# A relu in PSUM on ScalarE, against a maximum with minus the bias in VectorE's running sum

**Profile.** The page is one execution under the profiler, slowest core; times in us unless marked ns, Lnnn a source line. Parts: engine busy times, 40 slices in busy tenths (PEclk is TensorE's granted clock), DMA queues, the critical chain, the costliest instruction groups (busy, mean ns, idle before and its releaser), DMA issues.

```text
span 2203.3 us, 24806 instructions
## 1 busy us (share of the span) xinstructions
PE 2137.9 (97%) x8428; PEld 1436.0 (65%) x8428; DVE 1888.2 (86%) x1950; ACT 1586.0 (72%) x1816; POOL 1875.6 (85%) x1052
## 2 busy tenths in 40 slices
PE   0999999999999999999999999999999999999999
PEld 0566666666666666666666666666666666666665
DVE  2889899889998899888898889988898888998882
ACT  1776777777776777767777777777777778777663
POOL 7888898898998899888898889889898887777772
PEclk9999999999999999999999999999999999999999
DMA  3667767677666776677766686677776676666662
GB/s 80 161 148 168 182 150 154 144 187 168 150 150 151 181 169 150 148 164 167 165 151 147 167 189 143 150 155 175 169 160 145 149 184 162 146 142 144 151 140 55
DMA packets 113200, 339.33 MB, mean 154 GB/s; under 512 B 22641, under 2 KB 23409, under 8 KB 110130
## 3 DMA queue, kind: packets, MB, share of 16 engines
q0 software_dynamic: 47360, 226.53, 51.4%
q1 hardware_dynamic: 65714, 111.22, 15.7%
HBM read 11.56 MB, written 0.00 MB: 5 GB/s over the span
## 4 chain that ended last, share of the span: by engine, by line
PE 95%; POOL 1%; DMA 1%; DVE 1%; issue 1%; ACT 1%; SPq 0%
PE misc L405 20%; PE acc L414 20%; PE acc L422 20%; PE acc L415 20%; PE ybank L400 5%; PE acc L480 5%; POOL emb L289 1%; PE misc L466 1%; PE misc L488 1%; PE misc L458 1%; PE ybank L380 1%; DMA xr<-xr 1%; DVE raw L643 1%; PE misc L380 0%; ACT xr L563 0%
## 5 line engine op out<-in xcount | busy, mean ns | idle before, releaser
L313 POOL TENSOR_TENSOR low<-raw,high 128x1024 fp32r<-128x1024 f32 (+1 forms) x512 | 1424.2, 2785 | 149.1 <-PE acc L422 114.9
L558 ACT CAST high<-raw 128x1024 fp32r<-128x1024 f32 (+1 forms) x512 | 565.4, 1152 | 311.9 <-DVE raw L643 307.1
L643 DVE TENSOR_TENSOR raw<-ybank,xr 128x1024 f32<-128x1024 f32 (+1 forms) x512 | 671.9, 1353 | 21.1 <-DMA xr<-xr 9.5
L414 PE MATMUL acc<-high,w2h 128*128 128x512 f32 x1152 | 516.4, 448 | 0.0
L405 PE MATMUL misc<-whole,w1t 128*128 128x512 f32 x1024 | 484.0, 595 | 0.0
L643 DVE TENSOR_TENSOR sums<-ybank,xr 128x1536 f32<-128x1536 f32 x256 | 447.4, 1748 | 9.5 <-DMA minus<-sums 8.3
L415 PE MATMUL acc<-high,w2l 128*128 128x512 f32 x1152 | 454.3, 394 | 0.0
L556 ACT ACTIVATE minus<-sums 128x1536 fp32r<-128x1536 f32 x256 | 381.4, 1490 | 3.6 <-PE acc L422 0.5
L647 DVE TENSOR_TENSOR whole<-ybank,bsb 128x512 f32<-128x512 f32 x512 | 328.7, 683 | 54.3 <-ACT bsb L576 51.4
L422 PE MATMUL acc<-low,w2h 128*128 128x512 f32 x1152 | 354.9, 416 | 0.0
L307 POOL DMA_DIRECT2D minus<-sums x256 | 281.8, 1101 | 77.7 <-PE acc L415 66.4
(11 more groups left out here) (75 smaller groups left out, 1852.5 us busy)
## 6 DMA issues: line engine op xcount, KB each, us to landing
minus<-sums POOLq DMA_DIRECT2D x256, 768.0 KB, 6.8
xr<-xr SPq DMA_DIRECT2D x128, 224.0 KB
xr<-xr SPq DMA_DIRECT2D x128, 192.0 KB
xr<-xr SPq DMA_DIRECT2D x128, 160.0 KB, 2.5
emb<-neg POOLq DMA_DIRECT2D x16, 1024.0 KB, 6.8
xr<-xr SPq DMA_DIRECT2D x128, 96.0 KB, 2.4
xr<-xr SPq DMA_DIRECT2D x128, 64.0 KB
emb<-land SPq DMA_DIRECT2D x7, 1024.0 KB, 4.6
```

What stands on the lines that cost most here:

```text
L313: nc.gpsimd.tensor_tensor(rest_of(k), product_of(k), round_of(k).bitcast(F32), ALU.subtract)\
L414: nc.tensor.matmul(psum, weights[:, w, :], round_of(k)[:, i, :], start=first and i == 0, stop=False)
L558: nc.scalar.copy(round_of(k), product_of(k)).then_inc(s_round[k], 1)
L643: nc.vector.tensor_tensor(product_of(k), y, x, ALU.mult).then_inc(s_product[k], 1)
```

**Old kernel.**

| | before |
|---|---|
| median of the runs | 2203.86 us |
| the profiled execution: its time, its span | 2205.06 us, 2203.3 us |
| TensorE (PE) busy | 2137.9 us, 97% of the span |
| VectorE (DVE) busy | 1888.2 us, 86% |
| ScalarE (ACT) busy | 1586.0 us, 72% |
| GpSimd (POOL) busy | 1875.6 us, 85% |
| chain that ended last, by engine | PE 95%, POOL, DMA, DVE, ACT and issue 1% each |
| relu in PSUM, L573 | 128 times, median 654 ns |
| running sum, L678 | 120 times, median 692 ns; VectorE idle before it 86.3 us in all, for L573 |

**Task.**

```python
def _cin_layer(h, h0, W, b):
    Wr = W.reshape(W.shape[0], Hn, Mn)
    x = jnp.einsum('bhd,bmd,ohm->bod', h, h0, Wr) + b[None, :, None]
    return jax.nn.relu(x)
x1 = _cin_layer(h0, h0, W1, b1)             # 32 x 32 pairs -> 128
next_hidden, direct1 = x1[:, :64], x1[:, 64:]
direct2 = _cin_layer(next_hidden, h0, W2, b2)   # 64 x 32 pairs -> 128
z = jnp.sum(jnp.concatenate([direct1, direct2], axis=1), axis=-1)   # over the 64 numbers d
h = jnp.concatenate([z, dense_ctx], axis=1)
h = jnp.maximum(h @ W_top1 + b_top1, 0.0)
h = jnp.maximum(h @ W_top2 + b_top2, 0.0)
y = h @ W_top3
```

**Change tried.** ScalarE's relu on the bank `acc2` is gone. VectorE reads the bank as soon as the last rest has been contracted, takes the maximum with minus the bias and adds that to the running sum in one instruction. Since relu(s + b) = max(s, -b) + b, each tile's running sum starts with 16 times the bias, one for each chunk. Minus the bias and 16 times the bias are made once at the start, in two instructions of 128 x 1 on VectorE.

```diff
+        floor2 = sb("floor2", [P, 1])
+        bias2s = sb("bias2s", [P, 1])
...
-            if live(c - 2):
-                act.wait_ge(s_used[Z], c - 1)
-                sum2 = acc2[:, parity, :]
-                nc.scalar.activation(sum2, sum2, ACT.Relu, bias=bias2[:, :]).then_inc(s_relu2, 1)
...
-                dve.wait_ge(s_relu2, c - 1)
+                dve.wait_ge(s_used[Z], c - 1)
                 sum2 = acc2[:, parity, :]
                 if g == 2:
                     if past(t):
                         dve.wait_ge(s_zb, t)
-                    nc.vector.tensor_copy(z2[:, :], sum2).then_inc(s_z2, 1)
+                    nc.vector.tensor_scalar(z2[:, :], sum2, floor2[:, :], bias2s[:, :], ALU.max, ALU.add).then_inc(s_z2, 1)
                 else:
-                    nc.vector.tensor_tensor(z2[:, :], sum2, z2[:, :], ALU.add).then_inc(s_z2, 1)
+                    nc.vector.scalar_tensor_tensor(z2[:, :], sum2, floor2[:, :], z2[:, :], ALU.max, ALU.add).then_inc(s_z2, 1)
...
             dve.wait_ge(s_w, 16 * 5)
+            nc.vector.tensor_scalar_mul(floor2[:, :], bias2[:, :], -1.0).then_inc(s_floor, 1)
+            nc.vector.tensor_scalar_mul(bias2s[:, :], bias2[:, :], float(PER_TILE)).then_inc(s_floor, 1)
...
+            dve.wait_ge(s_floor, 2)
             dve.wait_ge(s_gath, 16 * FIELDS)
```

More of the change, by code:

```diff
@@ L225, in dlrm_tower @@
         s_rot3 = sem("s_rot3")
-        s_relu2 = sem("s_relu2")
+        s_floor = sem("s_floor")
         s_z1 = sem("s_z1")
```

**Effect.** The edit hardly moved the run time (+0.35%).

| | before | after |
|---|---|---|
| median of 6 runs each | 2204.21 us (2203.41 to 2206.51) | 2213.17 us (2210.43 to 2214.13) |
| ratio of the times | | 1.0035, 95% interval 1.0023 to 1.0046 |
| the profiled execution: its time, its span | 2205.06 us, 2203.3 us | 2210.43 us, 2208.6 us |

The change makes the kernel slower by 0.35%, about 7.7 us; the two medians lie 9.0 us apart, the two profiled executions 5.4. The first lines of the page of after say that it is not for want of room on the engines that the change touches: ScalarE lost 72 us of work (1586.0 to 1513.9), VectorE 3 us, and yet the span grew by 5.3 us and TensorE's busy time by 6.2 us, for the same 8428 matmuls.

What follows compares the result with a forecast made beforehand. The prediction took TensorE, busy 97% of the span, to bound the kernel. Its terms, steady state 0 and about 0.5 us off from scattered waits for VectorE, gave 2203.4 us, with 2201.0 to 2205.8 as the range.

Steps and rivals of the forecast that it cites:

- TensorE's own list loses no instruction: Steady state of each chunk: TensorE, busy 97% of the span, keeps all its instructions, so the change gains 0 there.
- a sum of zero for the steady state: Over the 128 chunks: removing 0.65 us of ScalarE per chunk was to change the kernel's time by 0.
- one wait of 49.4 us: At the start, TensorE waits for the first embedding rows; claimed to be nearly all of its idle time.
- taking the relu off ScalarE gains nothing: In each chunk the `bsb` copy starts at 1015.85 either way; VectorE's 0.69 + 0.39 us idle becomes about 1.08.
- The 0.5 us hoped for from scattered waits: Tiles where ScalarE is busier: some of TensorE's 3.9 us of waits for VectorE could go, about 0.5 us off.
- the fused sum: VectorE's running sum in each chunk: should keep its length, 0.69 us, as the same fused operation takes in L659.
- the 1.08 us of slack: VectorE's idle time around its sum in each chunk, available to absorb a longer fused sum before L647.
- the way to slower that the forecast named: Fused sum three times as long, 2.07 us: about 0.3 us reaches L647 per chunk, some 38 us; slower chance 0.03.

**Why the prediction was wrong.**

The forecast was no difference, 2203.4 us with 2201.0 to 2205.8 as the range; measured were 2213.17 us, 0.35% slower (0.23% to 0.46%).

**The step that failed: "TensorE's own list loses no instruction", and so a sum of zero for the steady state.** The list is the same, 8428 matmuls, and TensorE has no new wait above 0.5 us. But the step took for granted that the same list takes the same time, and it does not: a chunk takes 16.435 us instead of 16.38. The forecast read the waits, and this loss is in no wait; it lies in the distance from one layer-two matmul to the next, 233.7 ns instead of 232.8 on average. (In its reading of the waits it called one wait of 49.4 us nearly all of TensorE's idle time; it is three quarters of 65.4 us. Nothing hung on that.)

**The main cause is where the change's two small tiles are declared.** They stand ahead of the operands that TensorE streams in layer two (`minus`, `high`, `low`) and move them up by 64 bytes in SBUF against the layer-two weights, which stay. Two unused tiles in that place, put into the kernel before with nothing else changed, gave 2211.98 us beside 2205.42 (ratio 1.0034, 1.0022 to 1.0046). The change complete, with its tiles declared last, took 2206.27 us beside the same 2205.42 (ratio 1.0002, 0.9993 to 1.0011). So the layout accounts for the slowdown, and the code for none of it that can be measured. How the layout does it stays open.

**What was right: taking the relu off ScalarE gains nothing.** The forecast said that idle time would only move, from before VectorE's sum to behind it, because the copy that both wait for is released by TensorE. In after VectorE idles 1.13 us for that copy, where it idled 0.39, and ScalarE 1.06 us for TensorE, where it idled 0.49, and with the tiles declared last the time did not move. The 0.5 us hoped for from scattered waits is not shown: TensorE's wait for VectorE is 2.7 us instead of 3.9, but it is 3.6 us with the change complete and its tiles last, and 1.7 us in the kernel before with four unused tiles.

**A size that was a little off: the fused sum.** It was put at the 0.69 us of the same operation on half a bank with a constant in place of the 128 x 1 tile, and takes 0.74 us (median 743 ns). The 0.05 us were covered by the 1.08 us of slack that was reckoned, as VectorE's idle time behind the sum shows. So the way to slower that the forecast named, a sum so long that it reaches the next product, is not the one that came; a slower TensorE was not among its rivals.

**Open: by what rule the layout sets the pace.** With the streamed operands moved against the weights by the bytes given, a chunk took:

| moved by | chunk | ratio to before |
|---|---|---|
| 0 | 16.38 us | 1 |
| 32 | 16.27 us | 0.9949 |
| 64 | 16.44 us | 1.0034 |
| 96 (with the change's code) | 16.39 us | 1.0003 |
| 128 | 16.44 us | 1.0034 |
| 0, both moved by 64 | 16.39 us | 1.0007 |
| -32, weights alone moved by 32 | 16.265 us | 0.9944 |

A start on 64 bytes is not the rule (32 and 96 both give one, and differ), nor is the place within 128 bytes (0 and 128 differ). The last two rows speak for the distance between weights and streamed operands: with both moved, the time of before came back. Two such rows do not prove it, and in the run with the weights alone the bias stood elsewhere too. Nor was it tried which of the moved tiles counts: two unused tiles just ahead of `minus` gave the whole slowdown (ratio 1.0034), but they moved `raw` and all that is declared behind it along with `minus`, `high` and `low`. That two reads of SBUF get in each other's way at some distances is argued and was not shown.

The Trainium skill, on the page "TensorE: Matmul & The Clock Gate", section "Step-by-step: what each phase is for", says that TensorE reads streamed operand and weights through two independent ports of SBUF, so that loading the next weights takes no read bandwidth from the running matmul. No run here measured the ports. But weights moved by 32 bytes, with every streamed operand in its place, took the kernel from 2204.55 to 2192.38 us, so here the place of the weights counts for the pace; whether by the ports is open.

**What to carry to other kernels.**

Where TensorE is busy throughout and its waits are zero, a new tile can be a change to TensorE as well: compare its own pace, start to start, in both traces before explaining a small difference by the code that was edited. Declare new small tiles behind all others, or run the old kernel with an unused tile in their place; that one run parts layout from code. In a study of differences under half a per cent the layout has to be held fixed, since here 32 bytes were worth more (0.5%) than the 72 us of ScalarE's work that the change removed.

**What the runs showed of the hardware.**

Moving tiles in SBUF by 32 to 128 bytes, with the same instructions, put the kernel between 2192.17 and 2211.98 us, a band of 0.9%. It shows only in the layer-two matmuls: 229.5 to 234.0 ns from one to the next in the means of all the runs, while the layer-one matmuls kept 593 to 595 ns of modelled length. By steps, the 45 of a chunk that begin with a layer-two matmul add up to 11625 to 11793 ns over all the runs, the other 20 to 4656 to 4683 ns. The pace is steady: within a run about nine chunks in ten lie within 25 ns of the median chunk.

The difference is not one of TensorE's clock: the granted clock is 0.998 to 0.999 of full speed in all the runs, at 2192 us as at 2212. It is at full speed (2.4 GHz) from 80 us on in before and in after; between 60 and 80 us, while the first chunks fill the pipeline, it is 0.74 in before and 0.91 in after, so after lost less to it and not more.
